# Placing keys and queries through two queues, and another order of side products, in the first cross-attention of a four-stage kernel

### Which function is being tuned?

```python
def _L0_xattn_ref(x, y, wq, bq, wk, bk, wv, bv, wo, bo):      # 16 heads of 8
    q = (x @ wq + bq).reshape(B, Sq, H, D).transpose(0, 2, 1, 3)
    k = (y @ wk + bk).reshape(B, -1, H, D).transpose(0, 2, 1, 3)
    v = (y @ wv + bv).reshape(B, -1, H, D).transpose(0, 2, 1, 3)
    scores = jnp.einsum('bhqd,bhkd->bhqk', q, k) / jnp.sqrt(jnp.asarray(D, x.dtype))
    attn = jax.nn.softmax(scores, axis=-1)
    out = jnp.einsum('bhqk,bhkd->bhqd', attn, v)
    out = out.transpose(0, 2, 1, 3).reshape(B, Sq, E)
    return out @ wo + bo

x = x + jnp.tanh(g_xattn[0]) * _L0_xattn_ref(_layernorm(x), ctx_768, ...)   # ctx_768: 16 x 1601 x 96
x = x + jnp.tanh(g_ffn[0])   * _L0_ffn_ref(_layernorm(x), Wg, W1, W2, W3)   # 8 experts, top 2
x = x + jnp.tanh(g_xattn[1]) * _L1_xattn_ref(_layernorm(x), ctx_768, ...)
x = x + jnp.tanh(g_ffn[1])   * _L1_ffn_ref(_layernorm(x), ...)              # 2 local-attention layers
```

### What does the change do?

The key and query placements are split by the side i of the head pair: side 0 is issued by SP, side 1 by GpSimd, and each has a semaphore of its own. A group's high keys are issued as soon as all four high quarters are there, before the low ones. In the order of the units, Q moves from place 3.1 to 0.1, the last K quarter of tile 0 from 9.3 to 6.3, T of tile 1 from 9.9-12.8 to 14.3-15.8, K of tile 1 from 30.5-37.5 to 16.2-17.6 with three of its low parts made on TensorE and ScalarE instead of VectorE, and V of tile 1 from 13.4-15.6 to 20.8-32.8. LEAD grows from 5 to 6. GpSimd's expert loads are now between its placements.

```diff
-SHIFT_AT, LEAD, VALUES_AFTER = 0.5, 5, 0.6
+SHIFT_AT, LEAD, VALUES_AFTER = 0.5, 6, 0.6
-PLACES = {("H", 0): (-2.5, 2.3), ("Q", 0): (3.1,), ("G", 0): (-3.0, -1.2, 0.5, 7.5), ("G", 1): (2.6, 4.3, 6.3, 8.5),
-          ("K", 0): (1.3, 3.5, 5.3, 9.3), ("Glow", 0): (-2.0, 0.1, 1.2), ("Glow", 1): (3.4, 5.1, 7.1), ("Klow", 0): (2.1, 4.1, 6.0),
-          ("V", 0): (9.6, 10.3, 11.3, 12.3), ("T", 1): (9.9, 11.6, 12.1, 12.8), ("V", 1): (13.4, 14.6, 15.2, 15.6),
-          ("K", 1): (30.5, 33.5, 34.5, 37.5)}
+PLACES = {("H", 0): (-2.8, 2.8), ("Q", 0): (0.1,), ("G", 0): (-3.0, -1.5, 1.6, 9.2), ("G", 1): (3.6, 5.6, 7.2, 9.5),
+          ("K", 0): (1.2, 3.2, 4.6, 6.3), ("Glow", 0): (-2.0, 0.6, 2.6), ("Glow", 1): (4.4, 6.6, 8.4), ("Klow", 0): (2.3, 4.2, 5.4),
+          ("V", 0): (10.3, 11.3, 12.3, 13.6), ("T", 1): (14.3, 14.8, 15.3, 15.8), ("K", 1): (16.2, 16.6, 17.2, 17.6),
+          ("Klow", 1): (16.9, 17.4, 17.9), ("V", 1): (20.8, 24.8, 28.8, 32.8)}
...
+    def place_keys(self, eng, g, i, part):
+        slot, first, src = g % SLOTS, QH * (g % NQ), (self.k_hi, self.k_lo)[part][g // NQ]
         for pair in range(QP):
+            row = (first + 2 * pair + i) * HD1
+            for at in TERM_ROWS[2 * part:2 * part + 2]:
+                eng.dma_start(self.k4[slot][HALF * i + at:HALF * i + at + HD1, pair, :].bitcast(F32),
+                              src[row:row + HD1, :].bitcast(F32)).then_inc(self.k4_in[slot][i], 16)
...
@@ block.sync
-            a.place_queries(sp, q_parts, 0)
+            a.place_queries(sp, q_parts, 0, 0)
             sp.wait_ge(a.e["k4_filled"], 1)
-            sp.wait_ge(klo_done, KCH)
-            a.place_keys(sp, 1)
+            for part, done in enumerate((khi_done, klo_done)):
+                sp.wait_ge(done, KCH)
+                a.place_keys(sp, 1, 0, part)
...
-                    a.place_keys(sp, g + 2)
+                    may_place(sp, g + 2)
+                    for part in range(2):
+                        a.place_keys(sp, g + 2, 0, part)
@@ block.gpsimd
+            pool.wait_ge(q_stored, 32)
+            pool.wait_ge(a.e["q4_zeroed"], 1)
+            a.place_queries(pool, q_parts, 0, 1)
+            pool.wait_ge(a.e["k4_filled"], 1)
+            for part, done in enumerate((khi_done, klo_done)):
+                pool.wait_ge(done, KCH)
+                a.place_keys(pool, 1, 1, part)
+            a.fill_keys(pool, 2)
...
-            for part in range(4):
-                pool.wait_ge(shift_in[part % 2], SHIFT_ROWS_IN * (part // 2 + 1))
-                k.load_experts(pool, part)
+            for g in range(NGRP - 2):
+                pool.wait_ge(shift_done, g + 1)
+                may_place(pool, g + 2)
+                for part in range(2):
+                    a.place_keys(pool, g + 2, 1, part)
+                if g == 0:
+                    pool.wait_ge(a.e["q4_zeroed"], 2)
+                    for i in range(2):
+                        a.place_queries(pool, q_parts, 1, i)
+                    pool.wait_ge(first_q_done, QP)
+                    pool.wait_ge(first_k_done, KCH * QP)
+                    pool.wait_ge(v9_done, KCH)
+                if g < 4:
+                    pool.wait_ge(shift_in[g % 2], SHIFT_ROWS_IN * (g // 2 + 1))
+                    k.load_experts(pool, g)
```

More of the change, by code:

```diff
@@ L301, in __init__ @@
         self.ctx_in = [s.sem(f"ctx_in{i}") for i in range(B)]
-        self.q4_in = [s.sem(f"q4_in{i}") for i in range(B)]
-        self.k4_in = [s.sem(f"k4_in{i}") for i in range(SLOTS)]
+        self.q4_in = [[s.sem(f"q4_in{b}{i}") for i in range(2)] for b in range(B)]
+        self.k4_in = [[s.sem(f"k4_in{j}{i}") for i in range(2)] for j in range(SLOTS)]
     def load(self, sp):
@@ L329, in fill_keys @@
         eng.memset(self.k4[slot][:].bitcast(F32), 1.0).then_inc(self.e["k4_filled"], 1)
-    PLACED_A_GROUP = QP * 2 * len(TERM_ROWS)
-    def place_keys(self, eng, g):
-        slot, first = g % SLOTS, QH * (g % NQ)
+    PLACED_A_GROUP = QP * len(TERM_ROWS)
+    def place_keys(self, eng, g, i, part):
+        slot, first, src = g % SLOTS, QH * (g % NQ), (self.k_hi, self.k_lo)[part][g // NQ]
         for pair in range(QP):
[L337 to L342, removed]
+            row = (first + 2 * pair + i) * HD1
+            for at in TERM_ROWS[2 * part:2 * part + 2]:
+                eng.dma_start(self.k4[slot][HALF * i + at:HALF * i + at + HD1, pair, :].bitcast(F32),
+                              src[row:row + HD1, :].bitcast(F32)).then_inc(self.k4_in[slot][i], 16)
@@ L344, in keys_placed, with place_queries @@
     def keys_placed(self, eng, g):
         placed = g // SLOTS if g % SLOTS == 0 else g // SLOTS + 1
-        eng.wait_ge(self.k4_in[g % SLOTS], 16 * self.PLACED_A_GROUP * placed)
-    def place_queries(self, eng, parts, b):
+        for i in range(2):
+            eng.wait_ge(self.k4_in[g % SLOTS][i], 16 * self.PLACED_A_GROUP * placed)
+    def place_queries(self, eng, parts, b, i):
         first = QP if b == 0 else 0
[L352 to L356, removed]
@@ L358 @@
-    QUERIES_PLACED = 16 * 2 * len(TERM_ROWS)
+        for t, at in enumerate(TERM_ROWS):
+            src = parts[t % 2][:, b * S:(b + 1) * S].rearrange("(g r) n -> r g n", r=2 * HD1)
+            eng.dma_start(self.q4[b][HALF * i + at:HALF * i + at + HD1, first:H1 // 2, :].bitcast(F32),
+                          src[i * HD1:(i + 1) * HD1, first:H1 // 2]).then_inc(self.q4_in[b][i], 16)
+    QUERIES_PLACED = 16 * len(TERM_ROWS)
     def first_columns(self, s):
@@ L552, in heads_of, with may_place @@
             return g // NQ, QH * (g % NQ)
+        def may_place(eng, g):
+            if g < SLOTS:
+                eng.wait_ge(a.e["k4_filled"], g)
+            else:
+                eng.wait_ge(score_full, KT * (g - SLOTS + 1))
+            if g == NQ:
+                eng.wait_ge(klo_done, 2 * KCH)
         @block.sync
@@ L591, in _ @@
             pool.tensor_tensor(k.x[:], k.x[:], a.gated_bo[:].unsqueeze(1).broadcast_to([P, NT, D]), ALU.add).then_inc(bo_gated, 1)
-            for slot in range(2, SLOTS):
-                a.fill_keys(pool, slot)
+            a.fill_keys(pool, 3)
             pool.memset(q4[1][:].bitcast(F32), 0.0).then_inc(a.e["q4_zeroed"], 1)
             pool.memset(v9[1][:], 1.0).then_inc(a.e["v9_filled"], 1)
[L596 to L603, removed]
-            for part in range(4):
-                pool.wait_ge(shift_in[part % 2], SHIFT_ROWS_IN * (part // 2 + 1))
-                k.load_experts(pool, part)
+            for g in range(NGRP - 2):
[5 more added lines that the diff above has]
+                    pool.wait_ge(a.e["q4_zeroed"], 2)
+                    for i in range(2):
+                        a.place_queries(pool, q_parts, 1, i)
[5 more added lines that the diff above has]
+                    k.load_experts(pool, g)
         @block.tensor
@@ L651, in tops @@
                     if n == 1 or n % NQ == 0:
-                        pe.wait_ge(a.q4_in[b], a.QUERIES_PLACED)
+                        for side_of in a.q4_in[b]:
+                            pe.wait_ge(side_of, a.QUERIES_PLACED)
                 if bank in last:
```

### Where does the old version spend its time?

How to read it: one execution, slowest core, us unless ns; L and a number is a source line. 1 busy time by engine, 2 the same in 40 slices (tenths; PEclk the granted TensorE clock), 3 DMA queues, 4 the chain that set the end, 5 groups by cost and what they waited for, 6 DMA issues and landing times. The chain is left out here.

```text
span 530.2 us, 8719 instructions; the slowest of 8 cores (523.0 to 530.2 us)
## 1 busy us (share of the span) xinstructions
PE 435.2 (82%) x3208; PEld 301.1 (57%) x3208; DVE 325.8 (61%) x732; ACT 274.0 (52%) x529; POOL 109.1 (21%) x125
## 2 busy tenths in 40 slices
PE   8799698989979998957998976993577988477986
PEld 7235464444444544336886864882455886255875
DVE  4245268888978985026556666553895545896434
ACT  2344136677756777933435331451535845539634
POOL 4913021120300000004000032001584000683000
PEclk9567559999999999965999996897769999969999
DMA  4116342523532400019600000000000000000000
GB/s 89 47 42 83 48 87 27 119 54 53 112 41 42 60 5 2 1 45 262 169 7 2 1 0 0 1 2 1 0 1 0 1 2 0 1 1 0 3 1 21
DMA packets 20093, 19.02 MB, mean 36 GB/s; under 512 B 12207, under 2 KB 17576, under 8 KB 20050
## 3 DMA queue, kind: packets, MB, share of 16 engines
q1 hardware_dynamic: 18322, 15.12, 14.6%
q0 software_dynamic: 1728, 3.33, 2.7%
HBM read 11.84 MB, written 0.79 MB: 24 GB/s over the span
## 5 line engine op out<-in xcount | busy, mean ns | idle before, releaser
L890 DVE TENSOR_REDUCE a1m_maxima<-a1m_side 128x1 f32<-128x512 f32 (+1 forms) x208 | 126.7, 664 | 45.3 <-PE a1m_side L658 45.3
L832 ACT ACTIVATE a1m_probs<-a1m_score 128x1024 f32<-128x1024 f32 (+1 forms) x104 | 105.1, 1023 | 44.8 <-PE a1m_score L721 44.6
L658 PE MATMUL a1m_side<-a_k,a_q 64*128 64x512 f32 (+1 forms) x256 | 82.2, 448 | 14.6 <-DMA a_k<-a_k_lo 8.4
L658 PEld LDWEIGHTS a1m_side<-a_k,a_q 64*128 64x128 f32 x256 | 40.4, 200 | 61.9 <-DVE a1m_maxima L890 33.2
L721 PE MATMUL a1m_score<-a_q,a_k 64*128 64x256 f32 (+1 forms) x416 | 75.3, 315 | 0.1
L752 PE MATMUL a1m_o<-a1m_probs,a_v 128*9 128x256 f32 (+1 forms) x832 | 57.6, 385 | 1.9 <-ACT a1m_probs L832 1.8
L721 PEld LDWEIGHTS a1m_score<-a_q,a_k 64*128 64x128 f32 (+1 forms) x416 | 45.5, 185 | 4.7 <-issue 4.0
L752 PEld LDWEIGHTS a1m_o<-a1m_probs,a_v 128*9 128x9 f32 (+1 forms) x832 | 16.6, 90 | 27.6 <-issue 10.5
L1978 ACT ACTIVATE arena<-tr_score,tr_bias_s,tr_q_factor_s 128x128 f32<-128x128 f32 (+1 forms) x64 | 30.2, 508 | 2.8 <-DVE tr_bias_s L2054 2.7
L161 POOL MEMSET ln_power<- 128x4 f32 x4 | 0.4, 104 | 140.0 <-POOLq L91 139.8
L62 POOL DMA_DIRECT2D arena<-in_L_ffn_W_dram x16 | 11.4, 718 | 79.9 <-DMA a_q<-a1m_shift_rows 53.9
(11 more groups left out here) (315 smaller groups left out, 901.4 us busy)
## 6 DMA issues: line engine op xcount, KB each, us to landing
a_k<-a_k_hi SPq DMA_DIRECT2D x56, 50.0 KB
a_k<-a_k_lo SPq DMA_DIRECT2D x56, 50.0 KB
arena<-in_L_ffn_W_dram POOLq DMA_DIRECT2D x16, 128.0 KB, 3.9
t_wqkv<-in_L_ffn_wqkv_dram SPq DMA_DIRECT2D x2, 768.0 KB
m_w<-in_L_ffn_W_dram SPq DMA_DIRECT2D x1, 1364.0 KB, 7.3
a_ctx<-in_ctx_dram SPq DMA_DIRECT2D x2, 576.0 KB
f_ctx<-in_ctx_dram SPq DMA_DIRECT2D x2, 576.0 KB
t_w<-in_L_ffn_w_dram SPq DMA_DIRECT2D x2, 341.0 KB
```

The lines of the kernel that those rows point to most:

```text
L658: mm = pe.matmul(side[bank][:, j * width:(j + 1) * width], q4[b][rows, h0 // 2 + p, qt * P:(qt + 1) * P], k4[n % SLOTS][rows, p, at:at + w ...
L832: act.activation(probs[step % NPB][0:n, :], score_ps[step % 2][0:n, :], ACT.Exp, scale=float(HD1) ** -0.5).then_inc(probs_done, 1)
L890: dve.tensor_reduce(to, from_, X, ALU.max).then_inc(max_done, 1)
```

### What were the times without the change?

| | |
|---|---|
| median of 3 runs | 535.79 us (535.14 to 535.84) |
| profiled execution | 532.02 us, span of its slowest core 530.2 us |
| busy share of the span | PE 82%, DVE 61%, ACT 52%, POOL 21% |
| granted TensorE clock, 20 to 40, 40 to 60, 60 to 80 us | 0.61, 0.65, 0.50 |
| granted TensorE clock, 80 to 200 us | 1.00 |
| busy of 20 us, 80 to 100 us | PE 18.46, DVE 16.82, ACT 14.64 |

### What did the forecast say?

TensorE, mostly at the low clock, and once key placement bound the first 75 us, then VectorE; 5 to 6 us at the start, about 2 from VectorE, less 1.02 on ScalarE: about 6 less, 529.5 us (522 to 535).

### Did it help?

Change in run time: -3.9%.

The changed kernel takes 516.87 us (median of 4 runs, 513.51 to 530.3) against 535.82 us (535.14 to 538.61). The ratio is 0.9613, with a 95% interval of 0.9518 to 0.9708, so about 21 us (16 to 26) are gone, where 6 had been forecast.

The account below looks back on a forecast made before the run.

Parts of the forecast that it names:

- TensorE's wait of 4.89 us: Before group 1: with the last key quarter three units earlier and two queues, keys lie ready and the 4.89 us go.
- Some five to six us were to be won at the start: Up to the first scores at 74.4 us: some 5 to 6 us won, taken between 2.3 and 13 us.
- a guess between two clocks: Up to the first scores: about 22 us of TensorE work at the low clock, 2.3 us won; about 11 at full, 13 won.
- The dense part was priced at 2 us: After the first scores: three low parts of tile 1 leave VectorE, about 3 x 0.66 = 2 us.
- priced at a VectorE pass of 0.66 us each: Low parts of tile 1's key products: three leave VectorE, each priced as a reduction, about 2 us together.
- VectorE as the bound there: After the first scores: every M unit costs two VectorE reductions of 664 ns, with TensorE nearly as full.
- the value blocks put into the dense part merely replace the key products that leave it: Dense part: value blocks going in replace the key products that leave; no gain or loss was given for it.
- The tail, one more step of 1.02 us: At the end: the longer lead leaves one more step of 1.02 us on ScalarE, a loss.
- The feared loss: Later groups: GpSimd's placements land late, two more waits like 4.89 us, about 542 us; slower by over 0.2% had chance 0.11.

### Why was the prediction right in direction and too small?

It forecast 529.5 us (522 to 535); 516.87 was measured. The main cause of the outcome is that three kinds of waiting left stage one, which ends at 213.1 us instead of 225.2: waiting for keys at the start (5 us, the clock that rose with it included), keys that came late in the dense part (4.3 us), and four key products of tile 1 that stretched one group of it by 4.5 us (3.6 us of it gone). The prediction had counted only the first fully. In what follows, places in the stage are told by its F units; each turns the maxima of one group into shift rows and stands right behind the first product of the next group in every version.

- **The keys were to lie ready before group 1, so that TensorE's wait of 4.89 us for them goes; the wait changed its releaser instead.** In the changed kernel TensorE waits 1.41 us for keys and then 4.67 us for VectorE's maxima of group 0 (core 3). With the new order and one queue (loads moved) it waited 7.75 us for keys and none for the maxima, and F of group 1 came no later (70.4 us, median of eight cores, against 73.8 with two queues and 78.8 before). The first product of group 1 started at 53 to 55 us before, at 46 to 47.5 us with the queues alone (four of five cores) or the order alone, and at 39 to 42 us with both, on cores whose clock did not fall before 30 us. Yet with both F of group 1 came no sooner than with one of them.
- **Some five to six us were to be won at the start; the size held, but it was a guess between two clocks** (2.3 us at the low one, 13 at the full one). F of group 1, at the same M unit in all versions, moved from 78.8 to 73.8 us. On cores whose clock did not fall before 30 us it is 78.6 before (seven cores) and 71.9 after (four). On such cores the order alone gave 71.7 us and the queues alone 71.6: either half takes this gain, and both together no more. On the same cores TensorE had the low clock for 23.9 to 34.1 us between 30 and 95 us before, and for 10.2 to 23.9 us after; how much of the gain is the higher clock was not separated. The rows that the prediction read are of core 2, the only core before whose clock fell at 15 us already (granted clock 0.58 between 15 and 80 us, 0.74 to 0.82 on the others, which waited 5.0 to 11.6 us for the keys).
- **The dense part was priced at 2 us and gave 8.2; this is the step that failed.** The six intervals from F of group 1 to F of group 7 fell from 122.5 to 114.3 us. The prediction looked for key waits in the first 75 us only, and there was one at 141.7 us too (core 3): 2.95 us ahead of group 5, 0.5 us ahead of group 4, and a lower clock behind them (0.89 over the next group, which took 20.7 instead of 19.0 us). With the two queues and the old order, 118.2 us: these waits, with the lower clock behind them, were 4.3 us. With the expert loads of GpSimd moved behind the placements, one queue and the old order, 118.2 us again and no key wait: the queue was late only because of the loads beside it, with which its sixteen issues for group 5 took 14.2 us and without them 12.2. By the Trainium skill (DMA: Bandwidth & Descriptors, section "Issuing engines are not separate DMA queues") transfers started by different engines run interleaved on the same 16 DMA engines, and a second issuer saves only the sequencer's time, which it calls usually small. The trace agrees with the first: taking the loads away did as much here as adding the second queue. The time to issue was not small here: 14.2 us of a group of 18.8 us.
- **The key products of tile 1 were priced at a VectorE pass of 0.66 us each, three of them; they had cost 1.1 us each, four of them.** F of group 1 to F of group 2 was 23.3 us against 18.8 in a group without them, so 4.5 us; in the old trace VectorE waits 0.7 us for ScalarE's high copy ahead of three passes. The prediction had VectorE as the bound there and TensorE nearly as full; by the busy times of 80 to 100 us (18.46 against 16.82 us) TensorE was the fuller one. The new order leaves two value blocks in that interval, 19.7 us. With keys and values of tile 1 exchanged again in the changed kernel, at the new spacing, the interval took 20.5 us, and the one ahead of it 2 us less, so most of the gain is two units there instead of four (23.3 to 20.5 us), and less which of the two kinds they are (20.5 to 19.7). That the value blocks put into the dense part merely replace the key products that leave it was thus close for a single unit (0.4 us apart), but only two value blocks lie in that group now, where four key products had lain.
- **The tail, one more step of 1.02 us: right in sign.** F of group 7 to the end of the stage went from 24.0 to 24.5 us.
- **The feared loss, GpSimd's placements late behind its own expert loads, did not come; it was SP's half that came late, on a small scale.** GpSimd issues its keys ahead of its loads. On core 7 of the changed kernel its keys of group 5 had landed at 122.0 us; SP's, issued by 123.9 us, landed at 132.2, next to a load of 340 KB that landed at 132.0. TensorE waits 2.26 us there, and the granted clock of 100 to 200 us is 0.97 (core 0 waits 1.39 us and has 0.98, six other cores have 1.00). On all eight cores SP's half of group 5 landed 6.8 to 10.2 us behind GpSimd's. It did not set the sign.

In sum the stage ends at 213.1 us instead of 225.2 (medians of eight cores): 12 of the roughly 21 us. With the loads moved, the new order and one queue it ends at 210.1, and that kernel's 515.73 us equals the change's time within its spread. The prediction had no term for the other 9 us. About 3 of them lie behind stage one (median core 300.3 before, 297.5 after) in code that the change does not touch. In the two profiled runs the median core took 15.7 us less and the slowest one 13.4. The rest depends on how far a run's slowest core is from its median one: 1.1 to 19.9 us in fourteen runs of the kernel before, 3.5 to 18.3 us in four of the changed one. No run settles whether the change causes these; the cause of the 9 us stays open.

### What carries over to other kernels?

When a loop's period shrinks, look through the whole trace for transfers that finish just in time, and not only where the change acts: a placement that took 18 us from its first issue (123.9 us) to its last landing (141.7 us), in groups of 18.8 us, was already late once. Before a second queue is added, see what else runs beside the first; moving loads that nobody waits for yet is simpler, and with the new order it gave the same time (515.73 and 516.87 us). And follow a wait to its second releaser: when two producers end at nearly the same time, speeding up one only renames the wait.

### What was not expected of the hardware?

A stop of TensorE of about 3 us cost more than its own length on most cores, not on all. In the kernel before, the granted clock of 100 to 200 us was 0.97 or 0.98 on seven cores and 1.00 on core 2, which had waited for the same keys just as long (2.90 us at 150 us); with the queues alone, and with the loads moved, it was 1.00 on all eight. The group behind the stop took 20.7 us on core 3 and 19.0 us on core 2. That the clock follows how busy TensorE has been is what the Trainium skill says (TensorE: Matmul & The Clock Gate, section "What's actually happening"); the trace agrees on seven of eight cores.

Cores that run the same instructions came to F of group 0 up to 10 us apart (55.3 to 65.6 us in the run with the loads moved and the old order), with granted clocks of 0.79 to 0.58 between 15 and 80 us. Six of these cores had the low clock for 17 to 21 us from about 16 us on, as core 2 alone had in the profiled run of the kernel before; why it was these cores stays open. Starts of single runs can therefore be compared to a few us only between cores with the same clock there; intervals of the dense part without a key wait agree within 0.2 us (F2 to F3: 18.8 to 19.0 us on all eight cores of the kernel before).
